# A decoder layer on one core: a reordered prologue, and a new order of the query and key projections in every attention turn

### What is the reference?

```python
x = x + attention(layernorm(x), Wq, Wk, Wv, bq, bk, bv, Wo, bo)      # 16 heads of 64, causal
x = x + cross(ctx, ctx, layernorm(x), mask, W_out, b_out)            # 16 heads of 16, keys are ctx
x = x + experts(layernorm(x), shared_w1, ..., exp_w2, exp_b2)        # top 2 of 8, plus the shared one
```

### Which lines change?

The statistics of x are taken by quarters of four tiles each, and each quarter gets its reciprocal deviations at once. Six queued loads of the first head pair's weights move ahead of the second half of x. Twelve tiles are turned before the first turn and the last four in its steps 0 to 3. The first turn's queries and keys are projected into two accumulators in turn; ScalarE writes the high parts straight from them, and VectorE the low parts, where GpSimd did both. The turning of the context, the output matrix and the expert biases moves from the start to behind the seventh tile. `SLOTS` now takes the first half of the keys before the second half of the queries, in the prologue and in all turns; in the later turns GpSimd still splits them.

```diff
-        SLOTS = [("q", 0, 0), ("q", 1, 1), ("k", 0, 2), ("k", 1, 3), ("v", 0, 4), ("turn", 0, 0), ("v", 1, 5), ("turn", 1, 1)]
+        SLOTS = [("q", 0, 0), ("k", 0, 1), ("q", 1, 2), ("k", 1, 3), ("v", 0, 4), ("turn", 0, 0), ("v", 1, 5), ("turn", 1, 1)]
...
+        EARLY = 3 * TB // 2
+        QT = NT // 4
+
+        def prelude(tile, slot, prep):
+
+            for t in range(5):
                 tile(t)
-                if t >= TB:
-                    slot(t - TB)
-
-        stage1_banks = [tp[0], tp[1], acc[0]]
+            slot(0)
+            tile(5)
+            slot(1)
+            tile(6)
+            prep()
+            tile(7)
+            for t in range(TB, EARLY):
+                slot(2 + t - TB)
+                tile(t)
+            slot(6)
+            slot(7)
+
+        TILE_OF = {t - EARLY: t for t in range(EARLY, NT)}
+
+        def stage1_bank(t):
+            return tp[t % 2] if t < EARLY else acc[0]
...
+            load_x(0)
+            load_x(1)
+            for k, w in enumerate((bq, bk, bv)):
+                sp.dma_start(bias_in[k * NP:(k + 1) * NP, :], w.rearrange("(p h) d -> p (h d)", h=2)).then_inc(bias_in_sem, 16)
             load_pair(0)
+            load_x(2)
+            load_x(3)
...
+            def inverse_deviation(q):
+
+                at = slice(q * QT, (q + 1) * QT)
+                pool.wait_ge(stats_done, q + 1)
+                step(pool.tensor_scalar(rstd[:, at], mean_var[:, at, 1], EPS, None, ALU.add))
+                pool.tensor_tensor(rstd[:, at], rstd[:, at], power[:, at], ALU.pow).then_inc(rstd_done, 1)
+            inverse_deviation(0)
+            inverse_deviation(1)
...
+            inverse_deviation(2)
+            inverse_deviation(3)
 
             def weights_low(p):
...
-            for slot in range(len(SLOTS)):
-                parts(0, 0, slot)
+            pool.wait_ge(small_in, 16 * (2 * NB + 3))
+            for b in range(NB):
+                i = pool.tensor_copy(v_main[:, b, :, 0:CD], ctx_in[:, b, 0, :].rearrange("p (h d) -> p h d", d=CD))
+            i.then_inc(ctxT_copied, 1)
...
+            def statistics(q):
+
+                v.wait_ge(x_in[q], 16)
+                for t in range(q * QT, (q + 1) * QT):
+                    st = v.bn_stats(stats[:, t, :], x_sb[:, t, :])
+                step(st)
+                for t in range(q * QT, (q + 1) * QT):
+                    ag = v.bn_aggr(mean_var[:, t, :], stats[:, t, :])
+                ag.then_inc(stats_done, 1)
...
+                if t == 4:
+                    statistics(2)
+                    statistics(3)
+
+            def first_parts(slot):
+
+                what, half, k = SLOTS[slot]
+                if what not in "qk":
+                    value_parts(0, 0, slot)
+                    return
+                at = slice(half * HS, (half + 1) * HS)
+                new, hi, lo = fresh[k % 2], *((q_parts[0], q_parts[0]) if what == "q" else (k_hi[0], k_lo[0]))
+                own, other = half_rows, half_rows[::-1]
+                v.wait_ge(hi_ready, k + 1)
+                for to in (own, other) if what == "k" else (other,):
+                    for h in range(2):
+                        i = v.tensor_tensor(lo[h][to[h], at], new[own[h], :], hi[h][own[h], at].bitcast(F32), ALU.subtract)
+                i.then_inc(lo_ready, 1)
...
+            statistics(0)
+            statistics(1)
             normalize(0)
             normalize(1)
-            prelude(stage1_tile, lambda slot: value_parts(0, 0, slot))
-            for b in range(NB):
-                v.tensor_copy(v_main[:, b, :, 0:CD], ctx_in[:, b, 0, :].rearrange("p (h d) -> p h d", d=CD))
-            v.sem_inc(ctxT_copied, 1)
+            prelude(stage1_tile, first_parts, lambda: None)
...
+            def prep():
+
+                act.wait_ge(prep_turned, 1)
+                act.activation(w_outT[:].rearrange("p c d -> p (c d)"), sc[:, 1024:1536], ACT.Copy)
+                for b in range(NB):
+                    turned_ctx = sc[:, b * 512:b * 512 + C * K2].rearrange("p (c k) -> p c k", c=C)
+                    for r, of_half in enumerate(half_rows):
+                        for rows in half_rows:
+                            act.activation(ctxT[rows, b, r::2, :], turned_ctx[of_half], ACT.Copy)
+                act.activation(b1T[:], sc[:, 1536 + P:1536 + P + (NE + 1) * FJ], ACT.Copy).then_inc(ctxT_copied, 1)
...
+            def first_unit(slot):
+
+                what, half, k = SLOTS[slot]
+                if what == "turn":
+                    return
+                if slot == 0:
+                    act.wait_ge(bias_ready, 1)
+                if k >= 2:
+                    act.wait_ge(lo_ready, k - 1)
+                act.wait_ge(proj_done, k + 1)
+                kind = "qkv".index(what)
+                scale = DH ** -0.5 if what == "q" else 1.0
+                act.activation(fresh[k % 2], acc[k % 2 if what in "qk" else 0][:], ACT.Identity, bias=bias_now[:, kind:kind + 1],
+                               scale=scale).then_inc(fresh_ready, 1)
+                if what in "qk":
+                    hi = q_parts[0] if what == "q" else k_hi[0]
+                    at = slice(half * HS, (half + 1) * HS)
+                    own, other = half_rows, half_rows[::-1]
+                    for to in (own, other) if what == "k" else (own,):
+                        for h in range(2):
+                            i = act.activation(hi[h][to[h], at], acc[k % 2][own[h], :], ACT.Identity,
+                                               bias=bias_now[own[h], kind:kind + 1], scale=scale)
+                    i.then_inc(hi_ready, 1)
...
+            def first_weights(t):
+                stage1_tile(t)
+                if t == 0:
+                    weights_high(0)
+            prelude(first_weights, first_unit, prep)
...
+            def first_projection(slot):
+
+                what, half, k = SLOTS[slot]
+                if what == "turn":
+                    pe.wait_ge(fresh_ready, 5 + k)
+                    if k == 0:
+                        pe.wait_ge(hi_ready, QK)
+                    else:
+                        pe.wait_ge(v_taken, 1)
+                    for m in range(4):
+                        tr = pe.transpose(acc[1][:, m * P:(m + 1) * P], fresh[k][:, m * P:(m + 1) * P], ident[:])
+                    tr.then_inc(v_turned, 1)
+                    return
+                pe.wait_ge(xT_ready, (half + 1) * HS // P)
+                if slot == 0:
+                    pe.wait_ge(w_lo_ready, 1)
+                if k in (2, 3, 4):
+                    pe.wait_ge(hi_ready, k - 1)
+                multiply_pair(acc[k % 2 if what in "qk" else 0], "qkv".index(what), slice(half * HS, (half + 1) * HS))
...
+                        if not behind and UNIT_OF[s] == 0:
+                            pe.wait_ge(xT_ready, NT)
...
+            pe.wait_ge(ident_ready, 1)
+            prelude(stage1_tile, first_projection, prep)
+            pe.wait_ge(xT_ready, EARLY)
+            pe.wait_ge(consts_ready, 1)
```

More of the change, by code:

```diff
@@ L277, in decoder_layer @@
             "small_in", "w_in", "rows_in", "rest_in", "zeros_ready", "xs_zero")]
-        consts_ready, prep_turned, prep_copied = sem("consts_ready"), sem("prep_turned"), sem("prep_copied")
+        ident_ready, consts_ready, prep_turned = sem("ident_ready"), sem("consts_ready"), sem("prep_turned")
+        bias_in_sem, bias_turned, bias_ready = sem("bias_in"), sem("bias_turned"), sem("bias_ready")
         ctxT_copied = sem("ctxT_copied")
@@ L343, in decoder_layer @@
         HS = S // 2
-        def prelude(tile, slot):
-            for t in range(NT):
+        EARLY = 3 * TB // 2
+        QT = NT // 4
+        def prelude(tile, slot, prep):
+            for t in range(5):
                 tile(t)
-                if t >= TB:
-                    slot(t - TB)
-        stage1_banks = [tp[0], tp[1], acc[0]]
+            slot(0)
[12 more added lines that the diff above has]
+            return tp[t % 2] if t < EARLY else acc[0]
         def attention(turn, loop):
@@ L404, in _, with load_x @@
             sp.sem_inc(o_stored, 16 * FREE_2)
-            for q in range(4):
-                at = slice(q * NT // 4, (q + 1) * NT // 4)
+            def load_x(q):
+                at = slice(q * QT, (q + 1) * QT)
                 sp.dma_start(x_sb[:, at, :], xf[:, at, :]).then_inc(x_in[q], 16)
-            for b in range(NB):
[L410 to L416, removed]
             def load_pair(p):
@@ L423, in load_pair @@
                                      ).then_inc(w_pair_in, 16)
+            load_x(0)
+            load_x(1)
+            for k, w in enumerate((bq, bk, bv)):
+                sp.dma_start(bias_in[k * NP:(k + 1) * NP, :], w.rearrange("(p h) d -> p (h d)", h=2)).then_inc(bias_in_sem, 16)
             load_pair(0)
+            load_x(2)
+            load_x(3)
+            for b in range(NB):
+                sp.dma_start(ctx_in[:, b, 0, :], ctx[b, 0:P, :]).then_inc(small_in, 16)
```

(113 more changed lines are left out.)

### What did one profiled run look like?

One profiled execution on the slowest core, in us unless ns is written; L12 is line 12 of the kernel. 1 busy time (PEld: TensorE's weight loads), 2 busy tenths in 40 slices (PEclk: granted clock), 3 DMA queues, 4 the chain that ended last, 5 costly groups with the idle time before them and its releaser, 6 DMA issues.

```text
span 1410.3 us, 28634 instructions
## 1 busy us (share of the span) xinstructions
PE 1283.7 (91%) x9118; PEld 1150.7 (82%) x9118; DVE 1042.0 (74%) x2183; ACT 836.1 (59%) x1877; POOL 519.5 (37%) x553
## 2 busy tenths in 40 slices
PE   4699999999999999999689999999688999999997
PEld 2488888888888888888578788777588999999997
DVE  5377777677777777778577777778565888888878
ACT  2377777777777877777443334334333666666651
POOL 4657766666666766664001000000062000000036
PEclk9799999999999999999989999999689999999999
DMA  6201101010101101111421111100334677666645
GB/s 206 79 1 43 32 15 41 30 41 30 36 20 41 30 15 41 30 31 43 135 75 43 42 40 43 42 28 8 123 116 159 221 223 222 217 217 222 222 139 146
DMA packets 120266, 122.97 MB, mean 87 GB/s; under 512 B 20482, under 2 KB 109078, under 8 KB 120086
## 3 DMA queue, kind: packets, MB, share of 16 engines
q1 hardware_dynamic: 116374, 111.81, 25.7%
q0 software_dynamic: 3840, 10.49, 2.4%
HBM read 93.31 MB, written 28.97 MB: 87 GB/s over the span
## 4 chain that ended last, share of the span: by engine, by line
PE 71%; DVE 12%; ACT 6%; issue 5%; POOL 4%; DMA 1%; SPq 0%; DVEq 0%; ACTq 0%; POOLq 0%
PE acc L1521 11%; PE sc L1507 11%; PE acc L1340 11%; PE acc L1306 8%; PE sc L1321 8%; PE tp L1367 8%; PE acc L1459 4%; PE acc L1488 2%; POOL x_sorted L680 2%; PE sc L1406 2%; ACT arena L1108 2%; ACT arena_r L1116 1%; DVE arena_r L762 1%; PE tp L1468 1%; ACT wo_sb L1102 1%
## 5 line engine op out<-in xcount | busy, mean ns | idle before, releaser
L753 DVE TENSOR_REDUCE arena<-sc 128x1 f32<-128x128 f32 (+7 forms) x256 | 191.8, 749 | 76.7 <-PE sc L1324 76.7
L762 DVE TENSOR_TENSOR arena_r<-tp,arena_r 128x512 fp32r<-128x512 f32 (+3 forms) x384 | 201.3, 552 | 41.7 <-ACT arena_r L1116 35.7
L1108 ACT ACTIVATE arena<-sc,arena 128x128 f32<-128x128 f32 (+7 forms) x256 | 190.4, 744 | 22.5 <-DVE arena L753 22.5
L1116 ACT ACTIVATE arena_r<-tp 128x512 fp32r<-128x512 f32 (+3 forms) x384 | 176.6, 492 | 37.8 <-PE tp L1367 31.5
L1321 PE MATMUL sc<-arena_r 128*128 128x512 f32 (+3 forms) x768 | 194.0, 361 | 2.2 <-ACT arena L1108 2.2
L1521 PE MATMUL acc<-arena_r 128*128 128x256 f32 x1488 | 189.3, 288 | 6.8 <-DVE arena_r L995 6.8
L1222 ACT ACTIVATE arena<-sc,b1T 128x256 f32<-128x256 f32 x248 | 104.1, 472 | 153.3 <-PE sc L1507 139.3
L1521 PEld LDWEIGHTS acc<-arena_r 128*128 128x128 f32 x1488 | 184.4, 196 | 7.0 <-issue 7.0
L1367 PE MATMUL tp<-ident,arena 128*128 128x128 f32 x1152 | 176.5, 279 | 12.8 <-DVE arena_r L762 12.8
L1340 PE MATMUL acc<-arena_r 128*128 128x256 f32 (+1 forms) x1280 | 176.3, 284 | 12.3 <-DVE arena_r L762 8.0
L1340 PEld LDWEIGHTS acc<-arena_r 128*128 128x128 f32 x1280 | 161.2, 190 | 16.3 <-DVE arena_r L762 9.2
(11 more groups left out here) (195 smaller groups left out, 2341.6 us busy)
## 6 DMA issues: line engine op xcount, KB each, us to landing
arena<-in_L_ffn_exp_w_dram SPq DMA_DIRECT2D x23, 1024.0 KB, 5.6
arena<-in_L_ffn_exp_w_dram SPq DMA_DIRECT2D x46, 512.0 KB, 3.8
x_sb<-row_inverses SPq DMA_DIRECT2D x32, 256.0 KB, 3.9
attention_out<-x_sb SPq DMA_DIRECT2D x16, 512.0 KB, 2.8
arena<-attention_out SPq DMA_DIRECT2D x16, 512.0 KB, 4.0
x_sorted<-zero_rows SPq DMA_DIRECT2D x46, 128.0 KB, 2.1
arena<-x_sorted SPq DMA_DIRECT2D x23, 256.0 KB, 3.6
y_sorted<-arena SPq DMA_DIRECT2D x23, 256.0 KB, 5.5
```

The costliest lines, as they stand in the source:

```text
L753: v.tensor_reduce(neg_max[:, s % 2:s % 2 + 1], sc[:, (s % 2) * 1024:(s % 2) * 1024 + n], AX.X, ALU.max, negate=True).then_inc(max_done, 1)
L762: v.tensor_tensor(probT_lo[h][:, t0:t0 + m, at], tp[k][:, 0:m * P].rearrange("p (a b) -> p a b", b=P), probT_hi[h][:, t0:t0 + m, at].bitca ...
L1108: act.activation(prob[s % 2][:, 0:n], sc[:, (s % 2) * 1024:(s % 2) * 1024 + n], ACT.Exp, bias=neg_max[:, s % 2:s % 2 + 1], accum_out=row_s ...
L1116: act.activation(probT_hi[h][:, t0:t0 + m, i % 2 * P:(i % 2 + 1) * P], tp[k][:, 0:m * P].rearrange("p (a b) -> p a b", b=P), ACT.Copy).the ...
```

### What were the times without the change?

| | |
|---|---|
| time, median of 3 runs | 1416.14 us (1415.52 to 1417.38) |
| time of the profiled execution | 1411.91 us |
| its span | 1410.3 us |
| PE busy | 1283.7 us (91%) |
| DVE busy | 1042.0 us (74%) |
| ACT busy | 836.1 us (59%) |
| POOL busy | 519.5 us (37%) |

### Faster or slower?

Slower: a run takes 2.8% more time than it did.

| | before | after |
|---|---|---|
| time, median | 1416.76 us (4 runs) | 1457.89 us (1452.16 to 1459.56, 4 runs) |
| ratio | | 1.0283, 95% interval 1.0254 to 1.0313 |
| span of the profiled execution | 1410.3 us | 1456.4 us |
| PE busy | 1283.7 us | 1304.6 us |
| POOL busy | 519.5 us | 498.1 us |

What follows compares the result with a forecast made beforehand. TensorE was taken to wait in the prologue, mostly for GpSimd's splitting, and to be the bound in the turns (busy 19.16 us of 20). 1416 - 9 (prologue) + 27 (turns) = 1434 us, range 1408 to 1446.

Steps and rivals of the forecast that it cites:

- the mechanism of the stall: In the turns: GpSimd ends the first key half at about 118.0 us; ScalarE waits 3.3 us for its buffer, then TensorE waits.
- 2 us lost per turn, 27 us in all: In fifteen turns that prepare a next one: 2 us lost each, 30 us, less if the delay replaces another wait; 27 summed.
- The prologue: 9 us expected: Before turn 0: first projection at 22 us, first scores at about 50 instead of 60; 9 us gained after the moved tiles.
- a clock that falls less: In the prologue: the clock was to fall less, counted within the 9 us gained, with no size of its own.
- the four moved tiles: In turn 0: the four tiles moved there were to cost about 3 us, counted within the prologue's 9 us gained.
- The other side, 1407 us: Scores begin near 36 us (24 us gained), slack swallows half the stall (15 us lost); faster by over 0.2%: chance 0.20.

### Why the prediction missed

**The main cause.** The kernel lost 41 us because the new order puts a key half, which GpSimd splits in 8.1 us, where a query half of 4.3 us stood. In 14 of the 15 turns that prepare another, ScalarE comes to the second key half while GpSimd is still reading the first one from the same buffer, and waits about 3.25 us. With that take given a buffer of its own, and nothing else changed, the kernel ran in 1412.4 us instead of 1457.9.

**The direction and the mechanism of the stall were right.** The prediction said that GpSimd would end with the first key half at about 118.0 us, and ScalarE stand 3.3 us for it. In the trace GpSimd ended at 117.28 us in a turn that began 0.6 us earlier, and ScalarE stood for 3.25 us. It also said that TensorE would get as far as the second part of the five transposes that ran in one piece at 117.35 us before. It stopped there, ahead of the fifth, for 1.89 us.

The Trainium skill, in "PSUM — Partial Sum Buffer", section "Engine vs sequencer instructions", says that the queues of ScalarE, VectorE and GpSimd are strictly first in, first out. The trace agrees: in the 3.25 us ScalarE ran none of its later instructions, though the transposes that the next of them reads had ended at 115.29 us.

**The step that failed: 2 us lost per turn, 27 us in all.** The prediction took 2 us for each of fifteen turns and 3 us off, in case the delay replaced another wait. Turns 1 to 13 lost 42.0 us, 3.2 us each. Two parts were missing in the 2 us. First, in turns at full clock the loss was already about 2.4 us: TensorE's idle 1.9 us, and about 0.5 us that its busy time grew by (38.58 against 38.05 us in turn 1), for a reason that I did not find. The delay replaced no other wait: TensorE's other waits for VectorE in these turns are there as before (8.0 us in 12 waits before, 7.9 us in 12 after). Second, in seven of the 13 turns the granted clock fell behind the stall, and these turns lost 4.0 us; that is 1.5 us more each, about 11 us together. The forecast had no term for the clock in the turns, where it had stood at 1.00 in all 13 before. The measured sum is 7 x 4.0 + 6 x 2.4, about 42 us for turns 1 to 13; turn 14 has the wait too. Turn 0, which the fifteen counted in, does not have it.

The Trainium skill, in "TensorE: Matmul & The Clock Gate", section "What's actually happening", says that the default state is the throttled one and that activity releases it. The trace agrees as far as it goes: in turn 2 TensorE was idle for 1.91 of the 4 us ahead of a stretch with a granted clock of 0.59, and the clock came back (0.98 in the next 4 us) while it was busy throughout. In the six turns at full clock the same idle time was followed by no fall.

**The prologue: 9 us expected, 0.6 to 3.1 us there.** The first projection came at 20.66 us (I had said 22), but the scores of turn 0 only at 52.4 us (I had said 50). And they had begun at 57.5 us before, not at about 60: the row at 60.47 us that I had read them from is a later pair of them in the chain. So they came 5.1 us earlier, where 10 had been counted. The chain of waits of the changed kernel shows what filled the time (start, us, what):

```profile
20.66 2.90 PE acc L1376 x6
...
30.22 0.49 ACT w_outT L1124
...
34.05 0.23 ACT b1T L1130
34.28 0.28 ACT xT_hi L1134
34.59 0.43 DVE xT_lo L749
35.03 0.04 issue
35.07 2.93 PE acc L1376 x6
...
48.35 2.57 PE acc L1376 x6
```

By this chain, taking GpSimd's splitting (25 us) away did not shorten the path by as much because the same work then stands on ScalarE (27.16 to 29.81 and 41.30 to 43.96 us) and VectorE (43.99 to 46.78 us), and because ScalarE's copies of the context and the weights, from 30.2 to 34.3 us, now lie between the seventh tile and the third projection. No run moved one of these pieces, so what each costs is not shown. The third projection took 2.93 us, at a granted clock of 0.66 in 30 to 40 us; I had hoped for a clock that falls less, and in 50 to 60 us it was 0.50 as before. Turn 0 then grew by 4.8 us, to 44.51 us at a clock of 0.90. In the run with a buffer of its own for the second key half it took 42.45 us at 0.96, near the 0.95 of before, so I put some 2.8 us of it down to the four moved tiles (3 us predicted) and some 2 us to the lower clock. That clock isn't owed to the stall: with the old order back in all later turns, turn 0 took 44.42 us at 0.90. What is left at the start of turn 1 is a gain of 0.6 us in the changed kernel, and of 3.1 us in that run. By the two spans the whole is -0.6 us at the start of turn 1, +42.0 us in turns 1 to 13 and +4.7 us behind them, where the forecast had -9 and +27.

**The other side, 1407 us,** rested on first scores near 36 us, which came at 52.4, and on slack that would swallow half of the stall. There was less of it: before, TensorE had been idle only 19.0 us in the 514.55 us of turns 1 to 13, 17.0 us of that in waits for VectorE. Of ScalarE's 3.25 us about three quarters, 2.4 us, were passed on in a turn at full clock, and with the lower clock the turn lost 4.0 us, more than the wait itself.

**The range** ended at 1446 us because I had given the stall's cost only downward room. The lost time per turn should have had as much room above 2 us as below it.

### What carries over to other kernels?

When the order of jobs in a shared ring of buffers changes, lay out the time at which each buffer comes free against the time at which its next writer arrives; the same work in another order can move a free moment 4 us later and stop an engine that is not the bottleneck. If that engine works in program order and feeds the bottleneck one or two steps ahead, count most of the wait as lost, in each iteration (here, at full clock, 2.4 us of a wait of 3.25, and 1.0 us of one of 1.7 where the second key half was taken a step later), and add what the clock may cost behind an idle TensorE (1.5 us here, in about half of the turns). A third buffer for the one job that collides cured it here without changing the order back.

### What did the runs show of the hardware that I had not expected?

A stall of the same kind and length, 1.9 us of idle TensorE in turns of nearly the same work, was followed by a lower clock in seven of 13 turns and by none in the other six. In the kernel with the new order alone it came in eight of the 13, and not in the same ones: turn 1 had a clock of 1.00 in the changed kernel and 0.96 there, and turn 2 the other way round. So the work of a turn alone doesn't decide it. With the second key half taken a step later, at about half of the wait, it came in no turn (1.00 in each). Why some stalls were followed by it and others not was not tried and stays open.

Two smaller things stay open too. The kernel with a third buffer for the second key half and that with the old order in all turns after the first are both about 5 us faster than the one before by their medians, with intervals of 1.4 to 6.7 us and 3.5 to 7.2 us, while the traces show turn 1 beginning 3.1 and 1.2 us earlier and nothing gained in the turns. And of the 4.7 us that the changed kernel lost from turn 14 on, its stall should explain about 2.5, as in a turn at full clock; the two cured kernels also show about 3 us more there, and the one with the new order alone 6.8 us more, than the profiled execution before, which with 1411.91 us lay under the median of its kernel.
